# State-space stage: statistics from the stage before, one scan, output in token layout

**Trace summary.** The page is one execution under the profiler, slowest core; times in us unless marked ns, Lnnn a source line. Parts: engine busy times, 40 slices in busy tenths (PEclk is TensorE's granted clock), DMA queues, the critical chain, the costliest instruction groups (busy, mean ns, idle before and its releaser), DMA issues.

```text
span 1427.9 us, 27780 instructions
## 1 busy us (share of the span) xinstructions
PE 1351.1 (95%) x9670; PEld 1321.8 (93%) x9670; DVE 800.1 (56%) x2047; ACT 710.7 (50%) x1579; POOL 429.2 (30%) x406
## 2 busy tenths in 40 slices
PE   8999998999958877899999999999999999999997
PEld 8999997999957877899999999999999999999997
DVE  5688886777757786735435435435435435435432
ACT  4555555888847555535434435434434434434432
POOL 1467764111100567761111211111211122111111
PEclk9999999999996577899999999999999999999999
DMA  8950003000001123342322212212112202210000
GB/s 287 254 113 0 0 0 119 1 0 0 1 9 33 52 68 98 113 107 56 102 56 55 91 41 76 76 27 80 53 34 88 68 17 81 64 22 7 11 10 10
DMA packets 89390, 84.89 MB, mean 59 GB/s; under 512 B 39876, under 2 KB 80256, under 8 KB 89072
## 3 DMA queue, kind: packets, MB, share of 16 engines
q1 hardware_dynamic: 44496, 70.08, 15.7%
q0 software_dynamic: 44544, 13.22, 6.4%
q10 hardware_dynamic: 288, 0.79, 0.2%
HBM read 56.84 MB, written 32.56 MB: 63 GB/s over the span
## 4 chain that ended last, share of the span: by engine, by line
PE 58%; DVE 1%; ACT 1%; issue 0%; POOLq 0%; DVEq 0%
PE S L560 7%; PE S L561 7%; PE S L562 7%; PE O L916 7%; PE O L918 7%; PE O L917 7%; PE R L560 6%; PE R L562 6%; PE R L561 6%; PE X L834 1%; DVE hm L1558 0%; DVE mlo L1552 0%; POOLq L91 0%; ACT L1165 0%; ACT gl L1165 0%
## 5 line engine op out<-in xcount | busy, mean ns | idle before, releaser
L1676 POOL DMA_INDIRECT out_h<-ys,tix x72 | 152.1, 2113 | 640.9 <-ACT ys L1155 400.6
L1558 DVE TENSOR_TENSOR hm<-gl,S 128x374 f32<-128x374 f32 (+1 forms) x144 | 78.2, 543 | 333.9 <-ACT gl L1165 333.9
L916 PE MATMUL O<-wohi,mhi 128*124 128x256 f32 (+3 forms) x792 | 226.1, 285 | 3.5 <-DVE wolo L1500 3.1
L917 PE MATMUL O<-wolo,mhi 128*124 128x256 f32 (+3 forms) x792 | 223.3, 282 | 0.0
L918 PE MATMUL O<-wohi,mlo 128*124 128x256 f32 (+3 forms) x792 | 223.3, 282 | 0.0
L560 PE MATMUL S<-gxhi,whi 128*128 128x374 f32 (+3 forms) x576 | 193.3, 336 | 3.8 <-DVE hm L1558 3.8
L562 PE MATMUL S<-gxhi,wlo 128*128 128x374 f32 (+3 forms) x576 | 193.2, 335 | 0.0
L561 PE MATMUL S<-gxlo,whi 128*128 128x374 f32 (+3 forms) x576 | 193.2, 335 | 0.0
L560 PE MATMUL R<-gxhi,whi 128*128 128x374 f32 (+1 forms) x480 | 160.4, 334 | 0.0
L561 PE MATMUL R<-gxlo,whi 128*128 128x374 f32 (+1 forms) x480 | 160.0, 333 | 0.0
L562 PE MATMUL R<-gxhi,wlo 128*128 128x374 f32 (+1 forms) x480 | 160.0, 333 | 0.0
(11 more groups left out here) (250 smaller groups left out, 3291.5 us busy)
## 6 DMA issues: line engine op xcount, KB each, us to landing
wst<-in_w SPq DMA_DIRECT2D x16, 1368.0 KB, 8.8
wost<-in_wo SPq DMA_DIRECT2D x8, 1280.0 KB
xrows<-wst SPq DMA_DIRECT2D x1, 9275.0 KB, 47.9
pst<-in_patches SPq DMA_DIRECT2D x7, 864.0 KB, 6.0
out_h<-h SPq DMA_DIRECT2D x16, 276.0 KB
gr<-xrows SPq DMA_DIRECT2D x16, 258.8 KB
gr<-xrows SPq DMA_DIRECT2D x24, 128.4 KB
gr<-xrows SPq DMA_DIRECT2D x8, 256.7 KB
```

The lines of the kernel that those rows point to most:

```text
L916: nc.tensor.matmul(o, lh, wohi[0:hn, i, :], start=i == 0, stop=False)
L917: nc.tensor.matmul(o, lh, wolo[0:hn, i, :], start=False, stop=False)
L1558: nc.vector.tensor_tensor(hm[i % 2][0:hn, 0:n], gl[i % 2][0:hn, 0:n], banks((S, R)[i % 2], n, hn)[:, 1, :], ALU.mult).then_inc(s["hm_done" ...
L1676: pool.indirect_dma_start(out=out, out_offset=bass.IndirectOffsetOnAxis(tix[j][0:a, t:t + 1], 0), in_=ys[t][0:a, :], in_offset=None, bound ...
```

**Old kernel.**

| | before |
|---|---|
| time, median of 3 runs | 1436.05 us (1435.91 to 1437.53) |
| the profiled execution | 1429.67 us, span 1427.9 us |
| granted TensorE clock, mean of the span | 0.961 |
| PE busy | 1351.1 us, 95% of the span |
| DVE busy | 800.1 us, 56% |
| ACT busy | 710.7 us, 50% |
| POOL busy | 429.2 us, 30% |

**Task.**

```python
def _L1_attn_ref(x, B_w, C_w, log_A, D_param):      # x = layernorm(h): 64 x 69 x 256
    A = jnp.exp(log_A)                              # 128
    x_proj = jnp.einsum('bld,nd->bln', x, B_w)
    def step(h, u):
        h = A * h + u
        return (h, h)
    h0 = jnp.zeros((x.shape[0], B_w.shape[0]), x.dtype)
    _, hs = jax.lax.scan(step, h0, jnp.swapaxes(x_proj, 0, 1))
    y = jnp.einsum('lbn,dn->bld', hs, C_w)
    return y + x * D_param

h = h + _L1_attn_ref(_layernorm(h), ...)
h = h + _L1_ffn_ref(_layernorm(h), ...)             # router, top 2 of 8 experts
```

**Patch.**

- The mean and variance of chunks 0 to 13 for the state-space norm are taken by VectorE in the feed-forward loop (`state_stats`, `state_moments`, `state_keep`), those of the last two chunks in the first two chunks of the state-space stage. ScalarE takes the reciprocal deviations in two calls (`state_rstd`) for all chunks, not one per chunk. (Chunks 0 and 1 of the state-space stage are normed at the end of the feed-forward loop, as before.)
- `at` has 4 x 69 columns with a zero at the head of each sequence, so that one scan over 276 columns does the four sequences.
- The output is formed in token layout: `xhi`, `xlo`, `shi` and `slo` are the stationary side (128 x 92), and the weights `chi`, `clo` (256 columns) and the diagonal blocks `dhi`, `dlo` (128 columns) the moving side. Nine matmuls to a tile, 27 to a chunk, take the place of 12 matmuls of 276 columns and 6 back-transposes. The copy to `oT` goes; VectorE adds `O` into `h` (`add_out`).
- The order within a chunk changes on TensorE, ScalarE and VectorE; so does the drain behind the last chunk (shown in part). Some setup tiles lie elsewhere in memory, and the pad ahead of `rows` grows.

```diff
...
@@ -486,20 +490,6 @@
             pool.wait_ge(s["rstd_done"], n + 1)
             nc.gpsimd.tensor_tensor(nb[:], mn[:], rstd[:], ALU.mult).then_inc(s["nb_done"], 1)
 
-        def ln_rstd_act(act, n):
-
-            act.wait_ge(s["mv_done"], n + 1)
-            act.wait_ge(s["xn_done"], n)
-            nc.scalar.activation(lv[:], mv[:, :, 1], ACT.Ln, bias=epst[:, 0:1]).then_inc(s["lv_done"], 1)
-            act.wait_ge(s["lv_done"], n - (2 * NCH + 1))
-            nc.scalar.activation(rstd[:], lv[:], ACT.Exp, scale=-0.5).then_inc(s["rstd_done"], 1)
-
-        def ln_nb_dve(dve, n):
-
-            dve.wait_ge(s["rstd_done"], n + 1)
-            dve.wait_ge(s["xn_done"], n)
-            nc.vector.scalar_tensor_tensor(nb[:], mv[:, :, 0], -1.0, rstd[:], ALU.mult, ALU.mult).then_inc(s["nb_done"], 1)
-
         def ln_norm_act(act, n, c):
 
             act.wait_ge(s["nb_done"], n + 1)
@@ -507,6 +497,15 @@
             for t in range(TPC):
                 i = nc.scalar.activation(xt[:, t, :], tiles(h, c)[:, t, :], ACT.Identity,
                                          scale=rstd[:, t:t + 1], bias=nb[:, t:t + 1])
+            i.then_inc(s["xn_done"], 1)
+
+        def state_norm_act(act, n, c):
+
+            act.wait_ge(s["snb_done"], 1 if c < NCH - 2 else 2)
+            act.wait_ge(s["xT_done"], n)
+            for t in range(TPC):
+                k = slice(c * TPC + t, c * TPC + t + 1)
+                i = nc.scalar.activation(xt[:, t, :], tiles(h, c)[:, t, :], ACT.Identity, scale=srstd[:, k], bias=snb[:, k])
             i.then_inc(s["xn_done"], 1)
 
         def ahead(c):
@@ -740,17 +739,18 @@
             chunks(pe, ffn, NCH)
 
 
-            def skip_term(c, u):
-
-                pe.wait_ge(s["res_sb"], 2 * NCH + c)
-                for m in range(KD):
-                    mm3(banks(O, T)[:, m, :], dhi[:, m, :], dlo[:, m, :], xhi[u][:, m, :], xlo[u][:, m, :], True, False)
-
-            def state_term(c, u):
+            def state_out(c, u):
+
                 pe.wait_ge(s["s_lo"], c + 1)
-                for m in range(KD):
-                    ms = slice(m * P, (m + 1) * P)
-                    i = mm3(banks(O, T)[:, m, :], chi[:, ms], clo[:, ms], shi[u][:], slo[u][:], False, True)
+                pe.wait_ge(s["res_added"], 2 * NCH + c)
+                for t in range(TPC):
+                    ts = slice(t * TT, (t + 1) * TT)
+                    o = tok3(O)[:, t, :]
+                    nc.tensor.matmul(o, shi[u][:, ts], chi[:], start=True, stop=False)
+                    for k in range(KD):
+                        mm3(o[:, k * P:(k + 1) * P], xhi[u][:, k, ts], xlo[u][:, k, ts], dhi[:, k, :], dlo[:, k, :], False, False)
+                    nc.tensor.matmul(o, slo[u][:, ts], chi[:], start=False, stop=False)
+                    i = nc.tensor.matmul(o, shi[u][:, ts], clo[:], start=False, stop=True)
                 i.then_inc(s["so_ps"], 1)
 
             def router_transpose(c, dst=R):
@@ -791,28 +791,23 @@
                 n = c + 2 * NCH
                 if live(c, -1):
 
-                    pe.wait_ge(s["res_added"], 2 * NCH if fixed(c) and c < 2 else 2 * NCH + c - 2)
+                    pe.wait_ge(s["lo_done"], n + 1)
+                    if c < 2:
+                        pe.wait_ge(s["res_added"], 2 * NCH)
                     ln_transpose(pe, n + 1)
-                if live(c, 0):
-                    pe.wait_ge(s["lo_done"], n + 1)
-                    if not (fixed(c) and c == 0):
-                        pe.wait_ge(s["s_scan"], c)
-                    for k in range(KD):
-                        i = mm3(state_ps, bhi[:, k, :], blo[:, k, :], xhi[u][:, k, :], xlo[u][:, k, :],
-                                k == 0, k == KD - 1)
-                    i.then_inc(s["s_ps"], 1)
+                pe.wait_ge(s["lo_done"], n + 1)
+                if c:
+                    pe.wait_ge(s["s_scan"], c)
+                for k in range(KD):
+                    i = mm3(state_ps, bhi[:, k, :], blo[:, k, :], xhi[u][:, k, :], xlo[u][:, k, :],
+                            k == 0, k == KD - 1)
+                i.then_inc(s["s_ps"], 1)
                 if live(c, 1):
-                    state_term(c - 1, 1 - u)
-                if live(c, 2):
-                    if not live(c, -1):
-                        pe.wait_ge(s["res_added"], 2 * NCH + c - 2)
-                    back_transpose(pe, 2 * NCH + c - 2, n + 1 if live(c, -1) else 3 * NCH - 1)
+                    state_out(c - 1, 1 - u)
                 if u == 1 and live_group(half, ROUTE // 2):
                     if live(c, 5):
                         pe.wait_ge(s["lg_taken"], c - 4)
                     count_tokens(half - ROUTE // 2)
-                if live(c, 0):
-                    skip_term(c, u)
                 if live(c, 4):
                     if u == 1 and live_group(half, ROUTE // 2):
                         pe.wait_ge(s["rt"], (half - ROUTE // 2) * RT_ALL + RT_TAKEN)
...
@@ -957,7 +946,7 @@
                     for dst, src in ((bhi, b_st), (dhi, dmat[:])):
                         nc.scalar.activation(dst[:], src, ACT.Copy)
                     nc.scalar.activation(chi[:], c_st, ACT.Copy).then_inc(s["set_hi"], 1)
-                    nc.scalar.activation(at[:], lat[:].to_broadcast([P, L]), ACT.Exp).then_inc(s["set_act"], 1)
+                    nc.scalar.activation(at[:, :, 1:], lat[:].unsqueeze(2).to_broadcast([P, SEQ, L - 1]), ACT.Exp).then_inc(s["set_act"], 1)
             act.wait_ge(s["set_pe"], 1)
             nc.scalar.activation(vhi[:], banks(X, D), ACT.Copy)
             nc.scalar.activation(bvp[:], O[0:L, 0:D], ACT.Copy).then_inc(s["set_hi"], 1)
@@ -1015,6 +1004,12 @@
             chunks(act, attention, NCH)
 
 
+            def state_rstd(i, part):
+                act.wait_ge(s["sst_done"], (NCH - 2, NCH)[i])
+                nc.scalar.activation(srstd[:, part], smv[:, part, 1], ACT.Ln, bias=epst[:, 0:1]).then_inc(s["sln_done"], 1)
+                act.wait_ge(s["sln_done"], i + 1)
+                nc.scalar.activation(srstd[:, part], srstd[:, part], ACT.Exp, scale=-0.5).then_inc(s["srs_done"], 1)
+
             def ffn(c, u, first, last):
                 n = c + NCH
                 if not (fixed(c) and c < 2):
@@ -1031,6 +1026,7 @@
                     if f == 1:
                         ln_hi(act, n + 1, 1 - u)
                 if last:
+                    state_rstd(0, slice(0, (NCH - 2) * TPC))
                     result(NCH + c - 1, s["f_down"], c * KF, b2t)
                     result(NCH + c, s["f_down"], (c + 1) * KF, b2t)
 
@@ -1067,8 +1063,6 @@
 
             def ssm(c, u, half):
                 n = c + 2 * NCH
-                if live(c, -1):
-                    ln_hi(act, n + 1, 1 - u)
                 if live(c, 3):
                     rows_rstd(c - 3)
                 if live(c, 4):
@@ -1078,15 +1072,17 @@
                     act.wait_ge(s["so_ps"], c - 1)
                 nc.scalar.activation(shi[u][:], hs[u][:], ACT.Copy).then_inc(s["s_hi"], 1)
                 if live(c, 1):
-                    result(2 * NCH + c - 1, s["so_ps"], c, None)
-                if live(c, -2):
-                    ln_rstd_act(act, n + 2)
+                    act.wait_ge(s["so_ps"], c)
+                if live(c, -1):
+                    ln_hi(act, n + 1, 1 - u)
                 if u == 0 and live_group(half, ROUTE // 2):
                     exp_logits(half - ROUTE // 2)
                 if live(c, 3):
                     norm_rows(c - 3)
                 if live(c, -2):
-                    ln_norm_act(act, n + 2, c + 2)
+                    state_norm_act(act, n + 2, c + 2)
+                if c == 2:
+                    state_rstd(1, slice((NCH - 2) * TPC, NTILE))
                 if c == 1:
                     act.wait_ge(s["w_load"], 32)
                 if 1 <= c <= 4:
...
@@ -1310,6 +1306,29 @@
             chunks(dve, attention, NCH)
 
 
+            def state_stats(c):
+                dve.wait_ge(s["res_added"], NCH + c + 1)
+                stand_alone(dve)
+                for t in range(TPC):
+                    i = nc.vector.bn_stats(sst[:, t, :], tiles(h, c)[:, t, :])
+                i.then_inc(s["sbn_done"], 1)
+
+            def state_moments(c):
+                dve.wait_ge(s["sbn_done"], c + 1)
+                stand_alone(dve)
+                for t in range(TPC):
+                    i = nc.vector.bn_aggr(smt[:, t, :], sst[:, t, :])
+                i.then_inc(s["sag_done"], 1)
+
+            def state_keep(c):
+                dve.wait_ge(s["sag_done"], c + 1)
+                nc.vector.tensor_copy(tiles(smv, c), smt[:]).then_inc(s["sst_done"], 1)
+
+            def state_nb(i, part):
+                dve.wait_ge(s["srs_done"], i + 1)
+                nc.vector.scalar_tensor_tensor(snb[:, part], smv[:, part, 0], -1.0, srstd[:, part], ALU.mult,
+                                               ALU.mult).then_inc(s["snb_done"], 1)
+
             def ffn(c, u, first, last):
                 n = c + NCH
 
```

(92 more changed lines are left out.)

**Forecast.** VectorE was taken to bound the state-space stage: about 2.6 us off per chunk, half taken back, leaves 1.3 us for each of 15 chunks, some 20 us; feed-forward loses 2 us. Forecast 1418 us, range 1395 to 1441.

**Outcome.** The kernel now needs 1.0% more time.

The changed kernel took 1450.67 us (median of 4 runs, 1445.64 to 1452.71), the kernel before 1435.98 us (1432.84 to 1437.53): a ratio of 1.010, 95% interval 1.0069 to 1.0131. The profiled spans are 1449.1 us and 1427.9 us. The profiled execution of before (1429.67 us) lies 6.3 us under its median, so the two traces show 21.2 us where the medians differ by 14.7 us; 4.1 us of the 21.2 lie ahead of the first matmul of the feed-forward stage, where the change alters only the setup.

The account below looks back on a forecast made before the run.

Parts of the forecast that it names:

- VectorE sets the pace where the change acts: State-space stretch: VectorE, busy 16.07 us of 20, sets the pace; about 2.6 us per chunk come off its path.
- the 2.6 us summed beforehand: State-space, VectorE per chunk: statistics 1.1 us, small product with its wait 1.0, scans perhaps 0.3, plus the aggregations.
- TensorE gets about half a microsecond more per chunk: State-space output: new matmuls make 4.0 us a chunk, against 3.5 us for the old matmuls and back-transposes.
- The 0.2 us for a wide matmul: State-space output on TensorE: each of the nine new 256-column matmuls was put at some 0.2 us.
- The output now stands in the loop; I let that take back half of the gain: State-space loop add, norm, split, transpose, project, output: half of VectorE's gain goes, leaving 1.3 us for each of 15 chunks.
- The feed-forward loop mostly absorbs the statistics; 2 us are lost: Feed-forward loop: VectorE, busy 21.95 us of 30, mostly absorbs statistics of 1.5 us per chunk; 2 us are lost.
- The way to the other side: State-space: costlier 128-column matmuls or low clock, output a microsecond longer per chunk, 1449 us; chance 0.18 for slower by over 0.2%.
- the 0.3 us guessed: State-space, VectorE: perhaps 0.3 us per chunk saved of the four scans of 273 ns.

**Why the prediction was wrong.**

The forecast was 1418 us; the kernel took 1450.67 us against 1435.98 us, slower by 1.0%. The main cause is that the split of the next chunk into `xhi` and `xlo` comes too late, because a buffer is held longer. In the new output form the matmuls of a chunk's skip term read `xhi` and `xlo` one step later, together with the state term, so both of the two buffers are in use until the output is done. ScalarE's split of the next chunk then waits for the output matmuls: 34.5 us of waiting in 14 chunks. This turns VectorE's saving into a new wait. With a third pair of buffers, and the split moved to the front that they allow, the new form took 1410.58 us; with two, and the feed-forward order mended in both, 1438.12 us. With the split set as late in the old output form, where no buffer asks for it, the kernel went from 1410.61 to 1445.24 us; there `xhi` waited only 1.3 us in all for the output, so the late place alone is enough to cost this much. No run sets the wait for the buffer apart from the late place that it forces. The second cause is the place of the new statistics in the feed-forward loop, 12.6 us.

- **"VectorE sets the pace where the change acts": right, with the gain put too high.** With the statistics moved and the single scan, but the old output form, the kernel took 1410.61 us, 25.3 us less than before. From first to last scan it took 116.8 us, where before took 141.5. That is 24.7 us over 15 steps, 1.6 us a chunk, of the 2.6 us summed beforehand. What left VectorE had been busy some 1.7 us a chunk (statistics 1.07, aggregations 0.32, small product 0.16, scans 0.12), about what was gained. The sum also held 0.9 us of waiting for ScalarE's reciprocal deviation; much of it came back ahead of another small product, `rnb` (13.2 us of waiting in all, before 3.8).
- **"TensorE gets about half a microsecond more per chunk": right in direction, and harmless.** The 27 matmuls were put at 4.0 us a chunk. In the trace one chunk's output runs from 495.48 us to 499.43 us, when the addition that waits for it starts: 3.95 us, most of it at the lower clock level. (The 0.2 us for a wide matmul stood on no row; the traces have 0.21 us for 256 columns and 0.23 us for 276 at the lower level, about 0.12 and 0.13 us at the upper.) With three buffers the form with these matmuls took 1410.58 us, the form with 12 matmuls and 6 transposes 1410.61 us; the runs of each scatter by 6 to 7 us.
- **"The output now stands in the loop; I let that take back half of the gain": this step failed.** The loop was named but its length was not summed. It holds the output (3.95 us), the addition (0.95 us), the row statistics (1.4 us, ahead of the split only by order), `xlo` (0.69 us), the transposes and the projection: 9.42 us from one `xlo` to the next (492.31 to 501.73 us), about what a chunk took before. So not half but all of the gain went. A second branch of the loop, over ScalarE, was not named: its norms stood behind its wait for the output, and TensorE waited 21.8 us for them, 5.9 us for `xlo`. The loop exists because of the buffers, and the forecast didn't ask how long `xhi` stays in use. Order made part of it: with the ScalarE norms ahead of the wait for the output, and `xlo` ahead of the row statistics, the changed kernel took 1437.04 us, 13.6 us less. No run joins this order with the mended feed-forward order, so how much of the 27.5 us needs the third pair, and how much order alone gives back, stays open.
- **"The feed-forward loop mostly absorbs the statistics; 2 us are lost": this step failed too.** Their place cost 12.6 us. VectorE had time for them, but they stood ahead of the norm whose result TensorE's next transposes wait for: a chunk took 10.30 us from one back-transpose to the next (299.88 to 310.18 us), where before took 9.75 us (300.93 to 310.68 us). At the end of the stage, ScalarE's reciprocal deviations stood ahead of an output copy, and TensorE waited 3.79 us for it and then ran at the lower level. With the same work behind the norm and behind the copy the kernel took 1438.12 us, and the feed-forward stretch 2.1 us more than before: the 2 us were right for the work and wrong for its place.
- **The way to the other side, "TensorE stays at the low clock, so that the output matmuls end last in every chunk", 1449 us: nearly what came, but the new matmuls are not the reason.** Between 440 and 540 us the mean granted clock was 0.66 in the changed kernel, and ScalarE and VectorE did wait for the output matmuls. But the same matmuls were granted 0.79 with three buffers and 0.81 with the order altered, and the old form 0.69 before, 0.83 with the statistics moved, and 0.60 with the late split. So the low clock does not come with the form. The Trainium skill ("TensorE: Matmul & The Clock Gate", section "What's actually happening") says that the clock gate follows how busy the array has been recently; this trace agrees, with 0.43 us for a matmul of 0.29 us behind the 3.79 us wait. How much of the price of the late split is the clock and how much the waits themselves stays open: no run set the clock apart.

**What to carry to other kernels.**

When a change moves the use of an operand to a later step of a pipeline, count how long its buffer is now in use: with two buffers, one step more can close a ring from the last reader back to the next writer, which here gave away what another engine saved. Work moved into the idle time of an engine was nearly free here behind the results that others wait for, and cost 12.6 us ahead of them; the engine's busy share doesn't show that, the position of the work in the order does. Before a gain is claimed, sum the new loop, with every operation that the program order puts into it.

**What was not expected of the hardware.**

- The float32r matmuls with 128 moving columns and a 92-column stationary side are cheap: at the lower clock level they started 0.11 to 0.16 us apart, at the upper 0.06 to 0.08 us. Those of 276 columns started 0.23 and 0.13 us apart, so the small ones took somewhat more than their share of columns (128/276 of it, 0.11 and 0.06 us), but no multiple of it.
- One scan over 276 columns takes 0.73 us; the four of 69 columns that it replaces took 0.85 us together, since they overlap. The saving was 0.12 us a chunk, not the 0.3 us guessed.
- A late split cost many times its own length: 0.63 us of `xhi` and 0.72 us of `xlo`, moved behind the scan and the state split in the old output form, with the transposes behind them, cost 34.6 us in all, 2.3 us in each of 15 steps. TensorE's mean granted clock between 440 and 540 us was 0.60 with it and 0.83 without.
